# Partial sums in column groups for the low-rank products of a Mamba block

## The chip, the cores and the metric

The kernel runs on one core of one Trainium2 chip. The metric is the device time of one execution in microseconds, from launch to end. All data are fp32.

## The reference

Two layers over x of 128 sequences, 64 steps, 256 features, both conditioned on a vector per sequence. The first is a linear attention (softmax over q's features and over k's steps, k'v per head, then FiLM, SiLU and a projection), added to x. The second is a Mamba block, whose steps are taken in the order of a permutation. The part that matters here:

```
xz = h @ W_in; xm, z = split(xz)            # 256 -> 2 x 512
xm = silu(conv over 4 steps(xm))
xdbl = xm @ W_xp                            # 512 -> 64 + 16 + 16
dtr, Bm, Cm = split(xdbl)
dt = softplus(dtr @ W_dt + b_dt)            # 64 -> 512
A = -exp(A_log)                             # 512 x 16
per step:  hst = hst * exp(dt * A) + (dt * xm) * B      # 512 x 16 for each sequence
           y = sum over the 16 states of hst * C
y = (y + xm * D) * silu(z);  out = x + gate * (y @ W_out)
```

## The kernel before

It has two phases. The attention runs first over 64 tiles of 128 tokens and writes its output and the normalised rows to memory. Then comes the Mamba phase, which takes most of the time. It goes over 16 chunks of T = 4 steps; the 128 sequences lie on the partitions of the state, and on the columns (4 steps x 128 sequences = 512) of all that is kept with its features on the partitions.

**The scan.** A chunk has 64 items, one for each of 16 states n and 4 steps t, in blocks of eight. For an item, ScalarE (ACT in the profile) makes the decay exp(dt * A) in four passes, each for two steps (`make_decay`, L632); TensorE (PE) transposes it with four 128-column transposes into one of four banks (`turn_decay`, L527); VectorE (DVE) multiplies the bank by the state (`keep_state`, L742) and adds dt * x * B (`feed_state`, L752), two items at a time; GpSimd (POOL), and for every fourth state ACT, multiply the new state by C (`scale_state`, L452 and L675); TensorE transposes that and sums it into y (`sum_state`, L537).

**Slots.** Each engine has its own queue, written in advance: in slot i (0 to 63) TensorE turns item i + 2, does its side jobs and sums item i - 5. It may turn an item only when DVE has fed the item four before, and only when ACT has made that item's decays. ACT makes in slots 8b to 8b+7 the decays of the next block, two passes in a slot: those of item 42 in slots 36 and 37, those of item 43 in slots 38 and 39.

**Side jobs.** Beside the scan of chunk c the engines prepare chunk c + 1. `SLOTS` says in which slots TensorE does the pieces of each job (`fill`, L553): h (transposes of the rows), u and z (products with W_in), dtr (64 outputs), dt0 to dt3 (each 128 of the 512 outputs of W_dt), bc (B and C, 32 outputs, with the sequences on the partitions), x (transposes of dt * x), out0 and out1 (products with W_out of this and the last chunk). Two banks take turns as their target. ACT moves each result to SBUF in the slot behind its last piece (`move`, L635), in order with its decays. For dt it makes three passes (L654, L656, L670), and in the second slot after dt3's last it makes one Ln over all (L704), which needs another function table before and after. From slot 38 GpSimd finishes softplus. The loop body is run 18 times: first without a scan, for chunk 0's side jobs; then 16 times with a scan, of which 15 have the side jobs of a next chunk; a last one only finishes the sums and output products.

**What the change touches.** The lines of dtr, bc and dt in `fill`: dtr has four pieces, one product of 128 rows and 64 columns each, in the slots 22 to 25. bc has four pieces of four products; each takes 128 columns of x as the weights and streams 32 columns of W_xp. dt reads the 64 rows of dtrT. The other lines are the constants before the loop (in `mamba_vector`) and the load of W_dt in the attention phase.

TensorE's fp32 matmuls show as two records each, its transposes as one.

Of the kernel before, what the change touches and what calls it, by code (L numbers as in the profile page):

```python
# [19 lines left out]
ALU = mybir.AluOpType  # L20
ACT = mybir.ActivationFunctionType
# [4 lines left out]
P = 128  # L26
# [31 lines left out]
def build(nc, x, cond, itok, mask, norm_scale, norm_bias, Wq, bq, Wk, bk, Wv, bv,  # L58
# [10 lines left out]
    with ExitStack() as ctx:  # L69
# [9 lines left out]
        order = sb("order", [1, STEPS], dt=I32)  # L79
        w_in = sb("w_in", [P, FB, 2 * DI])  # L80
        w_xp = sb("w_xp", [P, CB, DTR + 2 * DS])
        w_dt = sb("w_dt", [DTR, DI])
        w_out = sb("w_out", [P, CB, D])
        d_diag = sb("d_diag", [P, CB, P])
        decay_rate = sb("decay_rate", [P, CB, DS])
# [65 lines left out]
        hT = sb("hT", [P, FB, TOK], ssm_mem)  # L151
        raw = sb("raw", [P, CB, (TAPS - 1) * P + TOK], ssm_mem)
        tmp = sb("tmp", [P, CB, TOK], ssm_mem)
        dtrT = sb("dtrT", [DTR, TOK], ssm_mem)
        xs, dtT, dtx, zs = ([None, None] for _ in range(4))
        for par in range(2):
            xs[par] = sb(f"xs{par}", [P, CB, TOK], ssm_mem)
# [2 lines left out]
            zs[par] = sb(f"zs{par}", [P, CB, TOK], ssm_mem)  # L160
        bc = sb("bc", [P, 2, T, 2 * DS], ssm_mem)
        tap = sb("tap", [P, TOK], ssm_mem)
        decay = sb("decay", [P, 2, GROUP, CB, HTOK], ssm_mem)
        scaled = sb("scaled", [P, RING, DI], ssm_mem)
        state = sb("state", [P, DS, DI], ssm_mem)
# [54 lines left out]
        def attention_iterations(eng, iteration):  # L220

            for j in range(TILES + STAGES - 1):
# [35 lines left out]


        JOBS = ("h0 h1 u0 u1 u2 u3 out1 z0 z1 z2 z3 "  # L260
                "dtr dt0 dt1 dt2 dt3 bc out0 x0 x1 x2 x3").split()

        SLOTS = dict(zip(JOBS, ((0,), (1,), (3, 4), (5, 6), (7, 8), (9, 10), (11, 12, 13),
                                (14, 15), (16, 17), (18, 19), (20, 21),
                                (22, 23, 24, 25), (27,), (29,), (31,), (33,), (35, 36, 37, 38),
                                (42, 43, 44), (48,), (50,), (52,), (54,))))

        POOL_TAPS = [(m, k) for m in (0, 1) for k in range(TAPS - 1)]
# [248 lines left out]
        def mamba_tensor(pe):  # L517
# [35 lines left out]
            def fill(c, par, job, piece):  # L553

                pieces = len(SLOTS[job])
                side = side_of(c, job)
                if piece == 0:
                    side_free(pe, c, job)
                kind, k = (job[:-1], int(job[-1])) if job[-1].isdigit() else (job, 0)
                if kind == "out":  # L560
                    of, z = (c, par) if k == 0 else (c - 1, 1 - par)
                    if piece == 0:
                        pe.wait_ge(s_gated, of * T + 2 * k + 2)
                    both = [(q, m) for q in range(2) for m in range(CB)]
                    for q, m in both[piece * 3:piece * 3 + 3]:
                        t = 2 * k + q
                        mm = pe.matmul(side[:, q * D:(q + 1) * D], zs[z][:, m, t * P:(t + 1) * P], w_out[:, m, :],  # L567
                                       start=(m == 0), stop=(m == CB - 1))
                elif kind == "z":
                    mm = pe.matmul(side[:, :], w_in[:, piece, DI + k * P:DI + (k + 1) * P], hT[:, piece, :],  # L570
                                   start=(piece == 0), stop=(piece == FB - 1))
                elif kind == "h":
                    pe.wait_ge(s_modulated, (c + 2) * 2)
                    for t in range(T):
                        mm = pe.transpose(side[:, t * P:(t + 1) * P], xg[:, t, k * P:(k + 1) * P], ident[:, :])
                elif kind == "u":
                    if piece == 0:
                        moved(pe, c, "h1")
                    mm = pe.matmul(side[:, :], w_in[:, piece, k * P:(k + 1) * P], hT[:, piece, :],  # L579
                                   start=(piece == 0), stop=(piece == FB - 1))  # L580
                elif kind == "dtr":
                    pe.wait_ge(s_xs, (c + 1) * CB + piece + 1)
                    m = X_ORDER[piece]
                    mm = pe.matmul(side[0:DTR, :], w_xp[:, m, 0:DTR], xs[1 - par][:, m, :],
                                   start=(piece == 0), stop=(piece == CB - 1))
                elif kind == "bc":
                    t = piece
                    for m in range(CB):
                        mm = pe.matmul(side[:, t * 2 * DS:(t + 1) * 2 * DS], xs[1 - par][:, m, t * P:(t + 1) * P],
                                       w_xp[:, m, DTR:DTR + 2 * DS], start=(m == 0), stop=(m == CB - 1))  # L590
                elif kind == "dt":
                    moved(pe, c, "dtr")
                    mm = pe.matmul(side[:, :], w_dt[:, k * P:(k + 1) * P], dtrT[:, :], start=True, stop=True)
                elif kind == "x":
                    pe.wait_ge(s_dtxT, (c + 2) * CB)
                    for m in range(CB):
                        mm = pe.transpose(side[:, m * P:(m + 1) * P], tmp[:, m, k * P:(k + 1) * P], ident[:, :])
                if piece == pieces - 1:
                    mm.then_inc(s_side_filled, 1)
# [19 lines left out]

        def mamba_scalar(act):  # L620
            attention_over(act)
            act.wait_ge(s_ssm_w, 16 * 6)
            act.activation(decay_rate[:, :, :], decay_rate[:, :, :], ACT.Exp).then_inc(s_prep_a, 1)
            act.wait_ge(s_prep, 1)

# [9 lines left out]
            def move(c, par, job):  # L635

                filled(act, c, job)
                side = side_of(c, job)
                kind, k = (job[:-1], int(job[-1])) if job[-1].isdigit() else (job, 0)
                if kind == "z":  # L640
                    ins = act.activation(zs[1 - par][:, k, :], side[:, :], ACT.Copy)  # L641
                elif kind == "h":
                    ins = act.activation(hT[:, k, :], side[:, :], ACT.Copy)  # L643
                elif kind == "u":
                    if k == 0:
                        act.wait_ge(s_carried, c + 2)
                    ins = act.activation(raw[:, k, (TAPS - 1) * P:], side[:, :], ACT.Copy)
                elif kind == "dtr":
                    ins = act.activation(dtrT[:, :], side[0:DTR, :], ACT.Copy)
                elif kind == "bc":  # L650
                    ins = act.activation(bc[:, 1 - par, :, :].rearrange("p a b -> p (a b)"),
                                         side[:, 0:T * 2 * DS], ACT.Copy)
                elif kind == "dt":
                    act.activation(dtT[1 - par][:, k, :], side[:, :], ACT.Relu, bias=dt_bias[:, k:k + 1])  # L654
                    act.wait_ge(s_xs, (c + 2) * CB)
                    ins = act.activation(tmp[:, k, :], side[:, :], ACT.Abs, bias=dt_bias[:, k:k + 1])  # L656
                elif kind == "x":
                    ins = act.activation(dtx[1 - par][:, k, :], side[:, :], ACT.Copy)
                ins.then_inc(s_side_moved[side_turn(c, job)[0]], 1)
                if kind == "u":  # L660

                    moved(act, c, job)
                    if k == 0:
                        reached(act, s_skip, c * T)
                    act.activation(xs[1 - par][:, k, :], raw[:, k, (TAPS - 1) * P:], ACT.Identity,  # L665
                                   scale=taps[:, k, TAPS - 1:TAPS], bias=conv_bias[:, k:k + 1]).then_inc(s_tap0, 1)
                if kind == "dt":

                    moved(act, c, job)
                    act.activation(tmp[:, k, :], tmp[:, k, :], ACT.Exp, scale=-1.0).then_inc(s_softexp, 1)  # L670
# [48 lines left out]
        def mamba_vector(ve):  # L719
            attention_over(ve)  # L720

            ve.wait_ge(s_ssm_w, 16 * 6)
            ve.tensor_scalar(w_xp[:, :, 0:DTR], w_xp[:, :, 0:DTR], 0.5, None, ALU.mult).then_inc(s_step, 1)
            ve.tensor_scalar(w_xp[:, :, DTR:DTR + DS], w_xp[:, :, DTR:DTR + DS], 0.25, None, ALU.mult)\
                .then_inc(s_step, 1)
# [1 line left out]
            for m in range(CB):  # L727
                ve.tensor_scalar(d_diag[:, m, :], ident[:, :], d_col[:, m:m + 1], 0.5, ALU.mult, ALU.mult)\
                    .then_inc(s_step, 1)
            ve.wait_ge(s_prep_a, 1)  # L730
            ve.tensor_scalar(decay_rate[:, :, :], decay_rate[:, :, :], -1.0, None, ALU.mult).then_inc(s_step, 1)
            ve.memset(state[:, :, :], 0.0).then_inc(s_step, 1)
            ve.wait_ge(s_step, 19 + 9)
            ve.sem_inc(s_prep, 1)

            def keep_state(c, i):
# [80 lines left out]
        def _(sp):  # L817
# [30 lines left out]
            def iteration(j, stages):  # L848
# [13 lines left out]
                if j == 3:  # L862
                    for dst, src in ((w_in[:, :, :], W_in), (w_xp[:, :, :], W_xp), (w_out[:, :, :], W_out)):
                        sp.dma_start(dst, src.rearrange("(c p) n -> p c n", p=P)).then_inc(s_ssm_w, 16)
                    sp.dma_start(w_dt[:, :], W_dt).then_inc(s_ssm_w, 16)
                    sp.dma_start(decay_rate[:, :, :], A_log.rearrange("(c p) n -> p c n", p=P)).then_inc(s_ssm_w, 16)
                    sp.dma_start(taps[:, :, :], conv_w.rearrange("(c p) o k -> p c (o k)", p=P)).then_inc(s_ssm_w, 16)

# [426 lines left out]
```

## Time and profile before

| | |
|---|---|
| median of 3 runs | 2334.24 us (2333.4 to 2334.27) |
| the profiled execution: time | 2334.89 us |
| its span | 2333.1 us |
| mean granted TensorE clock | 0.965 |
| busy share of the span | PE 88%, PEld 68%, DVE 84%, ACT 72%, POOL 70% |
| L632 ACT decays | 2048 passes, 866.5 us |
| L742 DVE, both forms | 1024 passes, 681.1 us |
| L752 DVE, both forms | 1024 passes, 713.7 us |
| L584 PE dtr | 128 records, 68.8 us |
| L589 PE bc | 512 records, 65.6 us |
| L593 PE dt | 128 records, 74.6 us |

PE is TensorE's matmuls, PEld its weight loads. A matmul's record includes its way through the array, so records overlap: the distance between starts says what a matmul costs the queue. In a timeline a row merges successive instructions of one kind; "[0.76 <-PE bank L593]" is idle time before the row and what ended it. In a table of windows the columns are the window, its length, the busy time of PE, PEld, DVE, ACT and POOL (or of the one engine asked for) with the number of instructions as (x682), PE's granted clock (1.00 is 2.4 GHz), the DMA share and GB/s.

### The profile page before, as it was taken

Reading aid. Unit: us, or ns where it says so; the run is one execution under the profiler, and the core shown is the slowest. Engines: PE = TensorE matmul, PEld = TensorE weight load, DVE = VectorE, ACT = ScalarE, POOL = GpSimd, SP = SyncE. Lnnn points to the kernel's source line nnn. Section 1 sums busy time; section 2 is a strip of 40 time slices with the busy share of each in tenths; the row PEclk is TensorE's granted clock in tenths of the full one; section 3 lists DMA queues with packets and bytes.
Section 4 is the critical chain, followed back from the end, with each engine's and each line's share of the span. In section 5 each row is a group of like instructions: output and inputs, shape, how many; then the busy total and the mean of one; then the engine's idle time right before and its main releaser. Section 6 shows DMA issues by size and latency. Waiting matters only on the chain. (4 is left out here: it accounts for less than half of the span.)

```text
span 2333.1 us, 44474 instructions
## 1 busy us (share of the span) xinstructions
PE 2051.4 (88%) x13497; PEld 1579.0 (68%) x13497; DVE 1969.4 (84%) x3686; ACT 1688.3 (72%) x3652; POOL 1635.2 (70%) x1800
## 2 busy tenths in 40 slices
PE   4899999995699999999999999999999999999870
PEld 3566666662467777777777777777777778777760
DVE  2788888884299898989889898989989898988983
ACT  0455555552688888898888879898888979888840
POOL 2799999985667676776767677776767677676530
PEclk8999999996699999999999999999999999999995
DMA  5122212211000000000000000000000000000218
GB/s 142 39 64 64 64 62 63 62 49 36 10 1 19 6 15 6 15 15 6 15 5 19 6 15 8 13 15 6 20 6 15 6 15 15 6 6 6 95 69 288
DMA packets 71471, 80.75 MB, mean 35 GB/s; under 512 B 12227, under 2 KB 63619, under 8 KB 69188
## 3 DMA queue, kind: packets, MB, share of 16 engines
q1 hardware_dynamic: 66052, 69.52, 9.3%
q10 hardware_dynamic: 5184, 8.39, 1.0%
q8 instruction: 112, 1.84, 0.3%
q14 instruction: 123, 1.01, 0.1%
HBM read 44.33 MB, written 33.55 MB: 33 GB/s over the span
## 5 line engine op out<-in xcount | busy, mean ns | idle before, releaser
L632 ACT ACTIVATE decay<-dtT,decay_rate 128x256 f32<-128x256 f32 x2048 | 866.5, 495 | 0.2
L527 PE MATMUL bank<-ident,decay 128*128 128x128 f32 x4096 | 622.4, 275 | 101.6 <-ACT decay L632 56.0
L537 PEld LDWEIGHTS bank<-ident,scaled 128*128 128x128 f32 x4096 | 486.2, 142 | 231.6 <-issue 193.1
L537 PE MATMUL bank<-ident,scaled 128*128 128x128 f32 x4096 | 622.8, 275 | 1.5 <-POOL scaled L452 1.4
L527 PEld LDWEIGHTS bank<-ident,decay 128*128 128x128 f32 x4096 | 471.7, 141 | 143.7 <-ACT decay L632 103.7
L452 POOL TENSOR_SCALAR scaled<-state,bc 128x512 f32<-128x512 f32 x384 | 278.2, 730 | 255.9 <-DVE state L752 209.3
L742 DVE TENSOR_TENSOR bank<-bank,state 128x512 f32<-128x512 f32 x512 | 340.8, 691 | 117.7 <-PE bank L527 111.5
L452 POOL TENSOR_SCALAR scaled<-fresh,bc 128x512 f32<-128x512 f32 x384 | 273.5, 717 | 235.0 <-DVE fresh L752 214.3
L742 DVE TENSOR_TENSOR bank<-bank,fresh 128x512 f32<-128x512 f32 x512 | 340.3, 690 | 58.9 <-PE bank L527 55.4
L752 DVE SCALAR_TENSOR_TENSOR fresh<-dtx,bc,bank 128x512 f32<-128x512 f32 x512 | 356.9, 737 | 0.0
L752 DVE SCALAR_TENSOR_TENSOR state<-dtx,bc,bank 128x512 f32<-128x512 f32 x512 | 356.8, 737 | 0.0
L1067 ACT ACTIVATE kT<-kT 128x256 f32<-128x256 f32 x64 | 26.6, 416 | 218.0 <-DVE kT L1231 218.0
L579 PE MATMUL bank<-hT,w_in 128*128 128x512 f32 x256 | 132.8, 606 | 10.5 <-ACT hT L643 10.5
L675 ACT ACTIVATE scaled<-state,bc 128x512 f32<-128x512 f32 x128 | 91.7, 716 | 59.7 <-DVE state L752 59.7
L468 POOL TENSOR_TENSOR xs<-xs,tap 128x512 f32<-128x512 f32 x96 | 129.4, 1348 | 4.3
L570 PE MATMUL bank<-hT,w_in 128*128 128x512 f32 x256 | 130.1, 594 | 1.4 <-ACT zs L641 1.4
L1003 PE MATMUL bank<-w_qv,xnT 128*128 128x512 f32 x256 | 130.8, 635 | 0.0
L567 PE MATMUL bank<-w_out,zs 128*128 128x256 f32 x512 | 126.2, 380 | 0.9 <-DVE zs L761 0.9
L798 DVE SCALAR_TENSOR_TENSOR xs<-raw,taps,xs 128x512 f32<-128x512 f32 x96 | 100.8, 1077 | 14.9 <-ACT xs L665 11.7
L993 PE MATMUL bank<-xnT,w_k 128*128 128x128 f32 x512 | 76.0, 293 | 38.1 <-ACT xnT L1086 38.1
L464 POOL TENSOR_SCALAR tap<-raw,taps 128x512 f32<-128x512 f32 x96 | 96.2, 1002 | 9.3 <-ACT xs L665 8.3
L675 ACT ACTIVATE scaled<-fresh,bc 128x512 f32<-128x512 f32 x128 | 90.8, 710 | 13.5 <-DVE fresh L752 13.4
(139 smaller groups left out, 3617.0 us busy)
## 6 DMA issues: line engine op xcount, KB each, us to landing
xt<-in_x_dram SPq DMA_DIRECT2D x64, 128.0 KB, 2.2
resid<-x SPq DMA_DIRECT2D x64, 128.0 KB, 1.8
normed<-xh SPq DMA_DIRECT2D x64, 128.0 KB, 1.7
xg<-normed SPq DMA_DIRECT2D x64, 128.0 KB, 2.1
ssm_out<-yo SPq DMA_DIRECT2D x32, 256.0 KB, 2.0
fin_r<-resid SPq DMA_DIRECT2D x8, 1024.0 KB, 13.2
mask_bc<-in_mask_BxS_ik_dram SPq DMA_DIRECT2D x64, 64.0 KB, 2.9
fin_y<-ssm_out SPq DMA_DIRECT2D x32, 128.0 KB, 3.0
```

Of the source, the lines that this page charges most:

```text
L452: gp.tensor_scalar(dst, h, cn, 1.0, ALU.mult, ALU.mult).then_inc(s_scaled_p, 1)
L468: gp.tensor_tensor(x, x, tap[:, :], ALU.add).then_inc(s_tapadd, 1)
L527: mm = pe.transpose(dec_bank[i % DECAY_BANKS][:, m * P:(m + 1) * P], decay[:, i // BLOCK % 2, n % GROUP, m, t % HALF * P:(t % HALF + 1) * ...
L537: mm = pe.matmul(y_bank[t % HALF][:, m * P:(m + 1) * P], scaled[:, i % RING, m * P:(m + 1) * P], ident[:, :], is_transpose=True, start=Fal ...
L567: mm = pe.matmul(side[:, q * D:(q + 1) * D], zs[z][:, m, t * P:(t + 1) * P], w_out[:, m, :], start=(m == 0), stop=(m == CB - 1))
L570: mm = pe.matmul(side[:, :], w_in[:, piece, DI + k * P:DI + (k + 1) * P], hT[:, piece, :], start=(piece == 0), stop=(piece == FB - 1))
L579: mm = pe.matmul(side[:, :], w_in[:, piece, k * P:(k + 1) * P], hT[:, piece, :], start=(piece == 0), stop=(piece == FB - 1))
L632: act.activation(decay[:, block % 2, e // CB, m, :], dtT[par][:, m, half * HTOK:(half + 1) * HTOK], ACT.Exp, scale=decay_rate[:, m, n:n + ...
L675: act.activation(dst, h, ACT.Copy, scale=cn).then_inc(s_scaled_a, 1)
L742: ve.tensor_tensor(dec_bank[i % DECAY_BANKS][:, :], dec_bank[i % DECAY_BANKS][:, :], h, ALU.mult)\
L752: ve.scalar_tensor_tensor(state_of(n, t), dtx[par][:, t, :], bc[:, par, t, n:n + 1], dec_bank[i % DECAY_BANKS][:, :], ALU.mult, ALU.add).t ...
L1003: mm = pe.matmul(b_qvp[:, :], xnT[:, k % 2, c, :], w_qv[:, c, :], start=(c == 0), stop=(c == FB - 1))
```

## The change

dtr is now made in two pieces of two products. The two products of a piece, each over 128 of the 512 features, go to the partitions 0 to 63 and 64 to 127 of the bank: these are two partial sums, each over 256 features. dtrT holds both, W_dt is loaded twice, one copy below the other, and dt's product over 128 rows adds the partial sums. B and C are made in the same way in two steps. A new job, bcT, makes four partial sums, one for each 128 features, on the partitions 32g to 32g+31, with the four steps' sequences on the columns, in two pieces of two products. ACT moves it to bcT in one pass. Then bc has two pieces of two products: each takes 128 columns of bcT as the weights and streams eye_sum, a 128x32 stack of four identities, which adds the partial sums and turns them. The slots of dtr, dt and bc are shifted: dt0 starts at slot 28 instead of 27.

```diff
-        w_dt = sb("w_dt", [DTR, DI])
+        w_dt = sb("w_dt", [P, DI])
+        eye_sum = sb("eye_sum", [P, 2 * DS])
...
-        dtrT = sb("dtrT", [DTR, TOK], ssm_mem)
+        dtrT = sb("dtrT", [P, TOK], ssm_mem)
...
+        bcT = sb("bcT", [P, TOK], ssm_mem)
...
-                "dtr dt0 dt1 dt2 dt3 bc out0 x0 x1 x2 x3").split()
+                "dtr bcT dt0 dt1 dt2 dt3 bc out0 x0 x1 x2 x3").split()
...
-                                (22, 23, 24, 25), (27,), (29,), (31,), (33,), (35, 36, 37, 38),
+                                (23, 25), (26, 27), (28,), (30,), (32,), (34,), (36, 37),
...
                 elif kind == "dtr":
-                    pe.wait_ge(s_xs, (c + 1) * CB + piece + 1)
-                    m = X_ORDER[piece]
-                    mm = pe.matmul(side[0:DTR, :], w_xp[:, m, 0:DTR], xs[1 - par][:, m, :],
-                                   start=(piece == 0), stop=(piece == CB - 1))
+                    pe.wait_ge(s_xs, (c + 1) * CB + 2 * piece + 2)
+                    for g in range(P // DTR):
+                        m = X_ORDER[2 * piece + g]
+                        mm = pe.matmul(side[g * DTR:(g + 1) * DTR, :], w_xp[:, m, 0:DTR], xs[1 - par][:, m, :],
+                                       start=(piece == 0), stop=(piece == pieces - 1), skip_group_check=True)
+                elif kind == "bcT":
+                    for g in (2 * piece, 2 * piece + 1):
+                        mm = pe.matmul(side[g * 2 * DS:(g + 1) * 2 * DS, :], w_xp[:, g, DTR:DTR + 2 * DS],
+                                       xs[1 - par][:, g, :], start=True, stop=True, tile_position=(0, g * 2 * DS))
                 elif kind == "bc":
-                    t = piece
-                    for m in range(CB):
-                        mm = pe.matmul(side[:, t * 2 * DS:(t + 1) * 2 * DS], xs[1 - par][:, m, t * P:(t + 1) * P],
-                                       w_xp[:, m, DTR:DTR + 2 * DS], start=(m == 0), stop=(m == CB - 1))
+                    if piece == 0:
+                        moved(pe, c, "bcT")
+                    for t in (2 * piece, 2 * piece + 1):
+                        mm = pe.matmul(side[:, t * 2 * DS:(t + 1) * 2 * DS], bcT[:, t * P:(t + 1) * P], eye_sum[:, :],
+                                       start=True, stop=True)
...
-                    ins = act.activation(dtrT[:, :], side[0:DTR, :], ACT.Copy)
+                    ins = act.activation(dtrT[:, :], side[:, :], ACT.Copy)
+                elif kind == "bcT":
+                    ins = act.activation(bcT[:, :], side[:, :], ACT.Copy)
...
+            ve.tensor_reduce(eye_sum[:, :], ident[:, :].rearrange("p (g e) -> p e g", e=2 * DS), AX.X, ALU.add)\
+                .then_inc(s_step, 1)
...
-                    sp.dma_start(w_dt[:, :], W_dt).then_inc(s_ssm_w, 16)
+                    for g in range(P // DTR):
+                        sp.dma_start(w_dt[g * DTR:(g + 1) * DTR, :], W_dt).then_inc(s_ssm_w, 16)
```

## Rows read from the trace of the kernel before

**Rows 1.** Windows, all engines: one chunk; slots with convolution; before the loop.

```profile
1390.02:1493.89 103.87, 97.98 (x682) 78.26 (x681) 94.58 (x145) 89.18 (x185) 73.99 (x80) 1.00 0.04 12
1370.00:1386.00 16.00, 15.82 (x96) 11.91 (x95) 15.79 (x23) 11.99 (x27) 12.09 (x12) 1.00 0.05 18
586.00:590.00 4.00, 3.28 (x4) 1.16 (x4) 0.00 (x0) 1.78 (x3) 2.77 (x2) 0.50 0.00 0
```

**Rows 2.** Timeline, DVE, two pairs of items.

```profile
1392.86 1.28 DVE L742 TENSOR_TENSOR bank<-bank,state 128x512 f32<-128x512 f32 x2
...
1395.37 0.69 DVE L742 TENSOR_TENSOR bank<-bank,state 128x512 f32<-128x512 f32 x1
```

**Rows 3.** Timeline, PE, slots 20 to 35: start, length, instructions.

```profile
1386.46 1.02 PE L570 MATMUL bank<-hT,w_in 128*128 128x512 f32 x2
1387.32 0.60 PE L537 MATMUL bank<-ident,scaled 128*128 128x128 f32 x4
1387.76 0.60 PE L527 MATMUL bank<-ident,decay 128*128 128x128 f32 x4
...
1389.49 0.60 PE L527 MATMUL bank<-ident,decay 128*128 128x128 f32 x4
1390.02 1.07 PE L584 MATMUL bank<-xs,w_xp 128*64 128x512 f32 x2
...
1391.52 0.60 PE L527 MATMUL bank<-ident,decay 128*128 128x128 f32 x4
...
1399.00 1.12 PE L593 MATMUL bank<-dtrT,w_dt 64*128 64x512 f32 x2
...
1410.70 0.98 PE L589 MATMUL bank<-w_xp,xs 128*128 128x32 f32 x8
1411.51 0.64 PE L537 MATMUL bank<-ident,scaled 128*128 128x128 f32 x4
```

**Rows 4.** Windows, ACT alone, dt0's first pass to slot 37's decays.

```profile
1400.16:1420.49 20.33, 20.14 (x36) 1.00 0.01 2
```

**Rows 5.** Timeline, ACT, slots 26 to 40.

```profile
1393.60 0.89 ACT L632 ACTIVATE decay<-dtT,decay_rate 128x256 f32<-128x256 f32 x2
1397.21 0.59 ACT L649 ACTIVATE dtrT<-bank 64x512 f32<-64x512 f32 x1 [2.72 <-PE bank L584]
1397.70 1.69 ACT L632 ACTIVATE decay<-dtT,decay_rate 128x256 f32<-128x256 f32 x4
1400.16 0.69 ACT L654 ACTIVATE dtT<-bank,col 128x512 f32<-128x512 f32 x1 [0.76 <-PE bank L593]
...
1418.87 1.71 ACT L632 ACTIVATE decay<-dtT,decay_rate 128x256 f32<-128x256 f32 x4
1420.48 0.71 ACT L675 ACTIVATE scaled<-fresh,bc 128x512 f32<-128x512 f32 x1
1421.10 1.69 ACT L632 ACTIVATE decay<-dtT,decay_rate 128x256 f32<-128x256 f32 x4
1422.70 0.25 ACT L651 ACTIVATE bc<-bank 128x128 f32<-128x128 f32 x1
1422.85 1.69 ACT L632 ACTIVATE decay<-dtT,decay_rate 128x256 f32<-128x256 f32 x4
```

**Rows 6.** Timeline, PE, the turns of slots 40 and 41.

```profile
1420.63 0.66 PE L527 MATMUL bank<-ident,decay 128*128 128x128 f32 x4 [1.56 <-ACT decay L632]
...
1422.84 0.66 PE L527 MATMUL bank<-ident,decay 128*128 128x128 f32 x4 [0.22 <-ACT decay L632]
```

**Rows 7.** Timeline, PE: products in 64-column halves, attention and first chunk.

```profile
301.46 0.66 PE L1012 MATMUL bank<-attnT,kq 128*64 128x128 f32 x8
302.05 0.44 PE L1022 MATMUL bank<-ident,kT 128*128 128x128 f32 x2
...
579.16 2.79 PE L584 MATMUL bank<-xs,w_xp 128*64 128x512 f32 x6 [1.24 <-ACT zs L641]
```

**Rows 8.** Timeline, dt's products and ACT's first pass, before the loop.

```profile
586.72 7.29 PE L593 MATMUL bank<-dtrT,w_dt 64*128 64x512 f32 x8 [0.77 <-ACT dtrT L649]
...
588.80 0.69 ACT L654 ACTIVATE dtT<-bank,col 128x512 f32<-128x512 f32 x1 [2.22 <-PE bank L593]
```

More of the change, by code:

```diff
@@ L621, in mamba_scalar @@
             attention_over(act)
-            act.wait_ge(s_ssm_w, 16 * 6)
+            act.wait_ge(s_ssm_w, 16 * 7)
             act.activation(decay_rate[:, :, :], decay_rate[:, :, :], ACT.Exp).then_inc(s_prep_a, 1)
@@ L720, in mamba_vector @@
             attention_over(ve)
-            ve.wait_ge(s_ssm_w, 16 * 6)
+            ve.wait_ge(s_ssm_w, 16 * 7)
             ve.tensor_scalar(w_xp[:, :, 0:DTR], w_xp[:, :, 0:DTR], 0.5, None, ALU.mult).then_inc(s_step, 1)
@@ L732, in mamba_vector @@
             ve.memset(state[:, :, :], 0.0).then_inc(s_step, 1)
-            ve.wait_ge(s_step, 19 + 9)
+            ve.wait_ge(s_step, 19 + 10)
             ve.sem_inc(s_prep, 1)
```

## The prediction

> **What bounds the kernel now.** I read the windows of the trace first, then the timelines of the engines one by one. In steady state one chunk (four time steps, one turn of the loop) takes 103.87 us, and in it DVE is busy 94.6, ACT 89.2 and TensorE's busy row shows 98.0 [rows 1]. No engine bounds the whole chunk, so the chunk has to be read by stretch. In 1370 to 1386, the slots in which DVE also has its share of the convolution, DVE is busy 15.79 of 16.00 [rows 1]: DVE bounds. DVE's pace with nothing beside it is two items in 2.51 us (1392.86 to 1395.37) [rows 2]. A slot of TensorE with no job beside it costs 0.87: the sum took 0.44 (1387.32 to 1387.76), and the turn is the same four 128-column transposes [rows 3]. So TensorE is faster than DVE wherever it has no job, and slower where it has a job in each slot: from slot 20 on it falls behind DVE's pace, and by slot 25 DVE has eaten the lead that four decay banks allow. Then ACT: it waits 2.72 us for the dtr product, 0.76 more for the first dt product, and starts dt0's passes at 1400.16 [rows 5]. From there to 1420.49 it is busy 20.14 of 20.33 us [rows 4], and TensorE, at slot 40, waits 1.56 us for decays that ACT has not made, and 0.22 at slot 41 [rows 6]. So the chain that sets the chunk goes: DVE to slot 20, TensorE from there to dt0's fill, ACT to the decays of slots 37 and 39, TensorE's output products, and DVE again. The changed jobs lie on its second and third link.
>
> **TensorE's side jobs.** Before, per chunk: a dtr slot runs from 1389.49 to 1391.52, 2.03 us, so its piece costs 2.03 - 0.87 = 1.16 [rows 3]. That is 0.30 over the two records of z at 0.86 (1386.46 to 1387.32) [rows 3], though it streams the same 512 columns twice: a price for entering and leaving the 64-column form. A dt piece has the same form of cost over 64 rows; its two records show 1.12 us where dtr's show 1.07 [rows 3], so 1.16 + 0.04 = 1.20. A bc piece costs 0.81 (1410.70 to 1411.51) and some 0.04 in the load behind it, 0.85 [rows 3]. Four of each: 4.64 + 4.80 + 3.40 = 12.84.
>
> After: dt reads 128 rows and should cost what z costs, 4 x 0.86 = 3.44. bc has 16 matmul records a chunk in place of 32; half of 3.40 is 1.70, but it has only four products where there were sixteen, so eight records: 8 x 0.10 = 0.8, with the exits 0.9. dtr has two pieces of two products, bcT two pieces of two. Everything hangs on whether the products of one piece run beside each other. If they do, a piece costs the old 1.16 plus a little, 1.17, four of them 4.68. If they don't, each has 0.87 more, 8.2.
>
> The nearest row for this is in the attention stage: eight records of 64 columns, 128 moving, begin at 301.46, and the next instruction starts at 302.05 [rows 7]. That is 0.59 us, where eight 128-column records cost 0.87 (twice 0.44) [rows 3]. There the products come in pairs on the two column halves, as they will here. Records on one half alone don't do this: six of dtr in the first chunk take 2.79 us, that is 5 intervals of 0.44 and a last one [rows 7]. So two halves run beside each other, and the 0.59 contains entry and exit. I take overlap for dtr (measured form, other length) and for bcT's 32-column groups (no row has that form; this is the weakest step). The bounds for the four pieces are 4.68 and 8.2; I take 4.68.
>
> The Trainium skill speaks against this. "TensorE: Matmul & The Clock Gate", section "What overlaps and what doesn't", says that a weight load overlaps a running matmul only when the row group differs, and that matmuls start and end strictly in program order. Here both products use all 128 rows, so by it the pieces would be serial, and the sum would be the 8.2 above. The row at 301.46 doesn't agree with that reading: its two halves use all rows too. The same page's part on packing small matmuls says that three 32-column tiles ran 2.38 times as fast as one after the other; no run here shows 32 columns.
>
> With overlap TensorE's side jobs are 3.44 + 0.9 + 4.68 = 9.02 instead of 12.84: 3.8 us less a chunk.
>
> **What of it reaches the end.** Follow the chain slot by slot. Slot 22 starts at 1389.49 [rows 3]. dtr's pieces are now at slots 23 and 25, bcT's at 26 and 27, dt0 at 28 instead of 27. Slot 25 starts at 1389.49 + 2 x 0.87 + 2.04 = 1393.27, and dtr is filled 1.65 after that (turn 0.44, entry 0.09, two records, the last 0.59 long), at 1394.9 instead of 1397.2. ACT, whose last decays before it began at 1393.6, moves it almost at once. That is the 2.72 us wait gone. But then bcT: slots 25 and 26 cost 2.04 each, so slot 27 starts at 1397.35 and bcT is filled at 1399.0. ACT is free at 1397.0 and waits 2.0 us for it: that is the new wait. Behind it in ACT's queue stand bcT's move (0.49, as dtr's: 1397.21 to 1397.70 [rows 5]), two decays (half of 1418.87 to 1420.48, 0.80), one scaling (1420.48 to 1421.10, 0.62) [rows 5], then dt0: 1399.01 + 0.49 + 0.80 + 0.62 = 1400.92. TensorE fills dt0 at 1399.39 + 1.50 = 1400.89: a dead heat. So dt0 starts at 1400.92, 0.76 later than now.
>
> From dt0's start ACT has 20.33 us of queue up to the decays of slot 37 [rows 4]. Since dt0 is one slot later, the decays and the scaling of slot 29 are already behind it: 20.33 - 0.80 - 0.62 = 18.91. It is done at 1419.83 instead of 1420.49, 0.65 sooner. The move of bc now comes before the decays of slot 39 instead of after, 0.15 (1422.70 to 1422.85) [rows 5]. So the decays of slot 39, which release slot 41 at 1422.84 [rows 6], come 0.50 sooner. TensorE by itself could be at slot 40 near 1415, and would wait there some 5 us for ACT. That is where the 3.8 us go: off the path, into a longer wait for ACT. From slot 41 on nothing is changed, and GpSimd's softplus starts at about the same time (the Ln ends 0.76 - 1.42 + 0.80 = 0.14 later). Would DVE bind instead? In slots 28 to 38 TensorE would now need 2.61 for two slots, DVE 2.51: no.
>
> Without overlap, dt0 would be filled 4 x 0.87 = 3.5 later.
>
> **Once, not per chunk.** In the chunk before the loop TensorE is at the half clock, granted 0.50 [rows 1], 1.2 GHz; it had been idle waiting for the last gate. dt0 to dt3 took 7.29 us for eight records, 0.9 each, behind a wait of 0.77 for dtr's move, and ACT followed at 588.80 [rows 8]. bcT now stands between: two pieces of two overlapped products, four record times of 0.9, less the 0.77 they cover: 2.8 later. At the full clock it would be 4 x 0.43 - 0.77 = 1.0. All that follows (dt, Ln, the x products, the first decays) shifts. I take 2.5. The DVE reduction for eye_sum stands in the setup, at most a 128x512 pass (0.69) [rows 2], mostly beside the load of the first rows: 0 to 0.7, taken as 0. The second w_dt load is one more 128 KB transfer in the attention stage, where no one waits for it: 0.
>
> **The sum.** Fifteen loop bodies have the jobs: 15 x -0.50 = -7.5, and +2.5: -5.0. The profiled execution took 2334.89, the median shown is 2334.24, 0.65 lower: 2334.24 - 5.0 = 2329.2, said as 2329.5 since the dead heat can only go one way.
>
> **Rivals.**
> *The column groups don't overlap* (the side on which it gets slower). Both serial: dt0 filled 3.5 later than 1400.9, at 1404.4, 4.2 later than now, less 1.42, plus 0.15: +3.0 a chunk, with the start 15 x 3.0 + 4 = +49: 2383. Only the 32-column groups serial: +1.75, dt0 at 1402.6, +1.2 a chunk: 2334 + 18 + 3 = 2355. It decides from 0.5 us on: that much more before dt0's fill and the gain is gone. For it: no row has 32 columns, and the skill's rule. Against: rows 7. Chance 0.14.
> *The new wait is dearer than I think*: bcT's slots cost 2.3 to 2.7 instead of 2.04, or ACT comes to bcT later. Each 0.5 is 7.5 us: 2334 to 2342. Chance 0.12.
> *TensorE's saving goes through*: if decays were not what holds slot 40 (say ACT's queue gets shorter because its waits move), up to 3.8 a chunk would come: 2334 - 57 + 2 = 2279, more likely half, 2305. For it: DVE idles 9.3 us in a chunk [rows 1] and mostly for TensorE. Against: ACT's 20.14 of 20.33 [rows 4]. Chance 0.08.
> The forecast, -9 to -1 us: 0.66.
>
> **How the numbers follow.** A measurement of this kernel can tell about 0.2%, 4.7 us, from no change. The forecast's centre lies on that line, so it gives 0.36 to faster and 0.30 to same. With the rivals: faster 0.36 + 0.08 = 0.44; slower 0.14 + 0.08 = 0.22; same 0.34. The range: forecast and the dearer wait, 2319 to 2345, leaves out the serial case and most of the pass-through.
>
> **What would show it.** Records of dtr in the loop: a slot with a dtr or bcT piece 2.04 long (right) or 2.9 (serial). dt records of 0.43 spacing with no gap before or behind. ACT's wait for dtr under 0.6, and a new one of about 2 for bcT. dt0's passes 0.8 later after slot 22's start. TensorE's wait for decays at slot 40 about 5 us where it was 1.56. Period 103.4. The forecast is wrong if the period is under 102.9 or over 103.9.

## The result and the profile after

The changed kernel takes 2353.32 us (median of 4, 2352.3 to 2354.55), the kernel before 2333.82 in the same comparison: ratio 1.0084, interval [1.0067, 1.0102]. It is 0.84% slower; 2329.5 was forecast. TensorE's busy time fell from 2051.4 to 2016.6 us and its mean granted clock from 0.965 to 0.947. The 34.8 us are less than the 15 x 3.8 = 57 that were meant, since what runs at the lower clock is busy for longer.

TensorE's timeline of one chunk of the changed kernel, in the slots of the changed jobs and then at slot 40 (L587 is dtr, L591 bcT, L601 dt, L597 bc; L529, L539 and L550 are L527, L537 and L548 of before):

```profile
1403.62 1.08 PE L587 MATMUL bank<-xs,w_xp 128*64 128x512 f32 x4
1404.63 0.66 PE L539 MATMUL bank<-ident,scaled 128*128 128x128 f32 x4
1405.12 0.60 PE L529 MATMUL bank<-ident,decay 128*128 128x128 f32 x4
1405.65 1.05 PE L591 MATMUL bank<-xs,w_xp 128*32 128x512 f32 x4
...
1407.13 0.60 PE L529 MATMUL bank<-ident,decay 128*128 128x128 f32 x4
...
1409.57 1.02 PE L601 MATMUL bank<-dtrT,w_dt 128*128 128x512 f32 x2
1410.43 0.60 PE L539 MATMUL bank<-ident,scaled 128*128 128x128 f32 x4
...
1424.31 0.60 PE L539 MATMUL bank<-ident,scaled 128*128 128x128 f32 x4
1429.71 1.11 PE L529 MATMUL bank<-ident,decay 128*128 128x128 f32 x4 [4.80 <-ACT decay L640]
1430.62 1.92 PE L550 MATMUL bank<-xs,d_diag 128*128 128x128 f32 x8
1432.32 1.06 PE L539 MATMUL bank<-ident,scaled 128*128 128x128 f32 x4
1433.18 1.06 PE L529 MATMUL bank<-ident,decay 128*128 128x128 f32 x4
```

The upper half is what the prediction wanted [rows 3]: dtr has four records in 1.08 us where it had two in 1.07, a bcT slot lasts 2.01 (1405.12 to 1407.13), dt costs 0.86. The lower half is what it left out. The skip term (L550, the products that add xm * D to y) follows slot 40's turn. In the kernel before it stood here:

```profile
1421.12 1.06 PE L548 MATMUL bank<-xs,d_diag 128*128 128x128 f32 x8
```

The wait at slot 40 is 4.80 us instead of 1.56 [rows 6]. Behind it the turn takes 0.91 us to the start of the skip term where it took 0.49 (1420.63 to 1421.12), and the skip term's eight records show 1.92 us instead of 1.06.

The windows of the changed kernel, columns as in the table of before; the first two are chunks, the others stretches of the chunk of the timeline:

```profile
1044.66:1148.70 104.04, 95.14 (x667) 77.12 (x666) 93.82 (x146) 89.67 (x185) 73.92 (x80) 0.98 0.04 11
...
1253.67:1359.34 105.67, 96.41 (x666) 78.39 (x665) 93.82 (x146) 89.65 (x185) 73.93 (x80) 0.97 0.04 11
1405.65:1424.30 18.65, 18.65 (x137) 14.70 (x137) 17.99 (x30) 16.68 (x36) 12.67 (x13) 1.00 0.00 0
1424.90:1429.71 4.81, 0.01 (x1) 0.00 (x1) 2.58 (x5) 4.77 (x6) 2.44 (x3) 0.86 0.02 5
1429.71:1435.49 5.78, 5.78 (x29) 5.78 (x30) 1.91 (x3) 5.78 (x15) 4.24 (x5) 0.52 0.00 1
1435.49:1440.00 4.51, 4.51 (x31) 4.10 (x30) 3.40 (x6) 4.51 (x12) 3.78 (x4) 1.00 0.00 0
```

TensorE works 18.65 of 18.65 us at the full clock, 2.4 GHz, then stands idle for 4.80, in which the mean granted clock is 0.86: the fall comes before the wait is over. Then it works 5.78 us without a gap at a granted clock of 0.52, nearly all of it at 1.2 GHz, until the full clock is back. The period, from a chunk's transposes of h to those of the next, was 103.86 to 104.22 us before, but for a first one of 102.57; now it is 104.0 to 105.7.

ACT's timeline of the same chunk:

```profile
1403.37 0.89 ACT L640 ACTIVATE decay<-dtT,decay_rate 128x256 f32<-128x256 f32 x2
1404.75 0.60 ACT L657 ACTIVATE dtrT<-bank 128x512 f32<-128x512 f32 x1 [0.49 <-PE bank L587]
1405.24 1.69 ACT L640 ACTIVATE decay<-dtT,decay_rate 128x256 f32<-128x256 f32 x4
1408.76 0.60 ACT L659 ACTIVATE bcT<-bank 128x512 f32<-128x512 f32 x1 [1.82 <-PE bank L591]
...
1410.66 0.67 ACT L664 ACTIVATE dtT<-bank,col 128x512 f32<-128x512 f32 x1
...
1428.75 0.91 ACT L640 ACTIVATE decay<-dtT,decay_rate 128x256 f32<-128x256 f32 x2
1429.56 0.71 ACT L685 ACTIVATE scaled<-fresh,bc 128x512 f32<-128x512 f32 x1
```

From the move of dtr to that of bcT are 4.01 us (predicted 2 x 2.04 = 4.08), on to dt0 1.90 (1.91), on to the end of slot 37's decays 18.90 (18.91).

### The profile page after: what moved, and what is told of

The parts are those of the page before. It is cut to its first block and busy times, and to the rows that moved or that the text cites. A ratio compares the mean times of both kernels' runs of the same rounds, so it can differ in the third digit from the quotient of the medians.

```text
span 2352.8 us, 43996 instructions
## 1 busy us (share of the span) xinstructions
PE 2016.6 (86%) x13241; PEld 1570.0 (67%) x13241; DVE 1958.7 (83%) x3687; ACT 1696.1 (72%) x3668; POOL 1633.1 (69%) x1800
## 5 line engine op out<-in xcount | busy, mean ns | idle before, releaser
L529 PE MATMUL bank<-ident,decay 128*128 128x128 f32 x4096 | 636.1, 279 | 146.3 <-ACT decay L640 106.9
L539 PEld LDWEIGHTS bank<-ident,scaled 128*128 128x128 f32 x4096 | 499.6, 144 | 219.2 <-issue 179.5
L539 PE MATMUL bank<-ident,scaled 128*128 128x128 f32 x4096 | 628.1, 277 | 1.5 <-POOL scaled L454 1.4
L529 PEld LDWEIGHTS bank<-ident,decay 128*128 128x128 f32 x4096 | 483.5, 144 | 185.6 <-ACT decay L640 144.7
L477 POOL TENSOR_TENSOR dtT<-dtT,tmp 128x512 f32<-128x512 f32 x64 | 81.4, 1272 | 45.1 <-ACT tmp L714 45.1
```

What stands on the lines that cost most here:

```text
L529: mm = pe.transpose(dec_bank[i % DECAY_BANKS][:, m * P:(m + 1) * P], decay[:, i // BLOCK % 2, n % GROUP, m, t % HALF * P:(t % HALF + 1) * ...
L539: mm = pe.matmul(y_bank[t % HALF][:, m * P:(m + 1) * P], scaled[:, i % RING, m * P:(m + 1) * P], ident[:, :], is_transpose=True, start=Fal ...
```

## The experiments

Theory A: the change did to ACT's chain what was predicted, but the wait it left TensorE lets the clock fall, and the slots behind it pay more than the 0.5 us won. Rival B: the new job costs ACT or DVE more than was worked out. Rival C: TensorE's time is what counts, and the order of the jobs or DVE's own work took the gain. A fall is a drop of the granted clock from 1.00 to 0.50. The kernel before took 2332.7 us in the comparisons of e1 to e4 and 2335.2 in the others; each ratio is to the one of its own comparison.

**e1: the changed kernel with work put into the idle time.**

```diff
                             fill(c, par, job, SLOTS[job].index(i))
+                    if scan and pre and i == 39:
+                        side_free(pe, c, "out0")
+                        for k in range(4):
+                            pe.matmul(side_of(c, "out0")[:, :], w_in[:, 0, 0:P], hT[:, 0, :], start=True, stop=True)
```

> The changed kernel with four more 128x512 products (3.47 us) on TensorE in slot 39 of each chunk, into a bank that is free then; their result is used by no one. Theory A (the clock): TensorE's 4.79 us of idle time before slot 40's turn lets the clock fall to 1.2 GHz, and the slots behind it pay. The filler cuts the idle time to 1.3 us, the granted clock stays 1.00 in the loop, slot 41 starts when ACT's decays are ready, the period is 103.4 us where the changed kernel has 104.0 to 105.7, and the time is 2328 (2324 to 2333): more work, less time. Rival B (the new job costs ACT or DVE more than was worked out, the clock is a bystander): the time stays at 2353 or gets longer.

Measured: 2329.17 us, ratio 0.9978 [0.9965, 0.9991] to the kernel before. TensorE's timeline and the windows of a chunk:

```profile
1412.93 3.60 PE L624 MATMUL bank<-hT,w_in 128*128 128x512 f32 x8
...
1418.32 0.66 PE L529 MATMUL bank<-ident,decay 128*128 128x128 f32 x4 [1.35 <-ACT decay L644]
1418.81 1.06 PE L550 MATMUL bank<-xs,d_diag 128*128 128x128 f32 x8
1419.70 0.60 PE L539 MATMUL bank<-ident,scaled 128*128 128x128 f32 x4
1420.68 0.66 PE L529 MATMUL bank<-ident,decay 128*128 128x128 f32 x4 [0.38 <-ACT decay L644]
```

```profile
1347.97:1451.28 103.31, 97.50 (x675) 77.27 (x673) 93.77 (x146) 89.67 (x185) 73.81 (x80) 1.00 0.04 12
```

TensorE has 3.4 us more to do in each chunk, and the kernel is 24 us faster than the changed one; 23.8 of them lie in the 14 periods from chunk 0 to chunk 14 (1445.8 us against 1469.6). The period of 103.31 is the 103.4 that the slot-by-slot count gave without a fall of the clock. Without the filler's 3.43 (1412.93 to 1416.36) TensorE is busy 94.07 of it, 3.9 less than before [rows 1], as the 3.8 of the prediction. ACT and DVE have the work of the changed kernel (89.67 and 93.77 busy against 89.67 and 93.82), which refutes B.

**e2: the kernel before with a part of the work taken out.**

```diff
                     t = piece
-                    for m in range(CB):
+                    for m in (0,):
...
-                                       w_xp[:, m, DTR:DTR + 2 * DS], start=(m == 0), stop=(m == CB - 1))
+                                       w_xp[:, m, DTR:DTR + 2 * DS], start=True, stop=True)
```

> The kernel before, with only one of the four products in each bc piece (B and C are summed over 128 features instead of 512, so the result is another one): 0.65 us less in each of slots 35 to 38, nothing else moved. Theory A (the clock): ACT still sets slot 40's turn, TensorE's wait there grows from 1.56 to about 4.1 us, the clock falls in each chunk, and the kernel gets slower though work was only taken away: 2345 to 2362. Rival C (TensorE's time counts, and what the change lost is due to the order of the jobs): 2334 or less, down to 2295.

Measured: 2360.72 us, ratio 1.0113 [1.0086, 1.014]. Its TensorE timeline at slot 40, and its windows:

```profile
1432.74 1.11 PE L527 MATMUL bank<-ident,decay 128*128 128x128 f32 x4 [4.24 <-ACT decay L632]
1433.64 1.91 PE L548 MATMUL bank<-xs,d_diag 128*128 128x128 f32 x8
1435.35 1.06 PE L537 MATMUL bank<-ident,scaled 128*128 128x128 f32 x4
```

```profile
1361.68:1467.30 105.62, 97.28 (x658) 77.79 (x657) 94.42 (x146) 89.16 (x184) 73.87 (x80) 0.97 0.03 11
1432.74:1438.00 5.26, 5.26 (x28) 5.26 (x29) 1.40 (x3) 5.26 (x14) 3.44 (x4) 0.56 0.01 3
```

Twelve products a chunk less, the jobs in their old order, and 28 us slower, which refutes C as well (2334 or less). This kernel has nothing of the change, so such a loss needs neither bcT nor the new order, only the longer wait. With e1 this shows the cause from both sides.

**e3: the changed kernel with out0 moved into the idle time.**

```diff
-                                (42, 43, 44), (48,), (50,), (52,), (54,))))
+                                (38, 39, 40), (48,), (50,), (52,), (54,))))
```

> The changed kernel with out0's three pieces in slots 38, 39 and 40 instead of 42, 43 and 44: real work of 2.6 us in the idle time. Theory A: the wait at slot 40 falls to about 2.2 us, the clock stays up in most chunks, and slots 42 to 44 lose 3.5 us of TensorE's queue; ACT's decays then hold DVE back at slots 48 to 50, so that of it 1.3 us a chunk remain against the kernel before: 2315 (2304 to 2325). Rival B: about 2350, with the period over 104.5. If out0's wait for the gate of DVE stalls TensorE in slot 38, there is a row with idle time ended by DVE before the first product of out0.

Measured: 2312.81 us, ratio 0.9909 [0.9878, 0.9939]. The wait at slot 40 is 1.76 us and no fall follows it; its first product waits 0.20 for DVE's gate. But there is a wait at slot 48 now, 1.71 us for GpSimd's softplus, and behind that one the clock falls in 12 of 15:

```profile
1408.28 0.66 PE L529 MATMUL bank<-ident,decay 128*128 128x128 f32 x4 [1.76 <-ACT decay L640]
...
1420.45 1.09 PE L605 MATMUL bank<-ident,tmp 128*128 128x128 f32 x4 [1.71 <-POOL tmp L480]
1421.33 1.06 PE L539 MATMUL bank<-ident,scaled 128*128 128x128 f32 x4
```

The first was followed by the full clock and the second by the half one, at nearly the same length. A little before the second stands a wait of 0.57 for DVE, but the three chunks without a fall have waits of 1.70 to 1.72 at slot 48 too. So the length of one wait alone doesn't tell what follows it. The expectation had named ACT's decays as what would bind at slot 48; it was the softplus.

**e4: the part for dtr and dt alone.** No bcT job; eye_sum is still built, but nothing reads it. The lines of bc in `fill` are again those of before, and the lines of bcT are left out.

```diff
-                "dtr bcT dt0 dt1 dt2 dt3 bc out0 x0 x1 x2 x3").split()
+                "dtr dt0 dt1 dt2 dt3 bc out0 x0 x1 x2 x3").split()
...
-                                (23, 25), (26, 27), (28,), (30,), (32,), (34,), (36, 37),
+                                (23, 25), (27,), (29,), (31,), (33,), (35, 36, 37, 38),
...
```

> dtr's two column halves and dt over 128 rows alone: no bcT, bc as before in slots 35 to 38, dt0 to dt3 in their old slots 27, 29, 31, 33, dtr in 23 and 25. Theory A with the chain of slots: dtr and dt0 are filled 2.3 and 2.5 us earlier, ACT starts dt0 2.5 sooner and has nothing more to do, so the decays of slots 37 and 39 come 2.5 sooner; TensorE waits about 2.6 us at slot 40. If the clock stays up: period 101.4, time 2298. If it falls: up to 2320. In either case bcT's slots ahead of dt0 are what took the gain of the change. Rival C (the gain was never there, since DVE bounds the chunk at 94.6 us of work): 2325 to 2335.

Measured: 2308.2 us, ratio 0.9896 [0.9868, 0.9924]. Of the six chunks without a fall four take 101.4 to 101.6 (101.4 expected) and two 102.0; those with one take 102.6 to 103.05. TensorE waits 2.23 us at slot 40, and the clock fell behind that in 9 of 15:

```profile
1403.49 1.11 PE L529 MATMUL bank<-ident,decay 128*128 128x128 f32 x4 [2.23 <-ACT decay L635]
1404.39 1.91 PE L550 MATMUL bank<-xs,d_diag 128*128 128x128 f32 x8
```

ACT's first pass of dt0 starts 8.24 us behind slot 22's turn here, where it was 10.67 before and is 11.40 in the changed kernel. So the other half of the change was good, and bcT's two slots ahead of dt0 took most of it: with the clock up, a chunk takes 101.5 here and 103.3 with bcT (e1), against 103.87 before. C is refuted here too.

**e6 and e9: this with out0 early**, in slots 38 to 40 (e6) or 39 to 41 (e9). The edit is that of e3 on top of e4.

> dtr's halves and dt over 128 rows alone (2308 us), with out0 in slots 38, 39 and 40 as well, where TensorE idles 2.23 us and the clock fell in most chunks. Theory A: out0's 2.6 us fill the wait at slot 40, the clock stays up there, and slots 42 to 44 are free of it: period 100.8 instead of 101.5 to 103.1, time 2287 (2283 to 2300). Rival C (DVE's own work or ACT's decays bound it already): 2300 or more.

> As the kernel with dtr's halves alone and out0 early, but out0 in slots 39, 40 and 41. TensorE's wait at slot 40 is then 2.23 - 1.3 = 0.9 us, and slots 40 and 41 are 2.2 us longer behind the point at which ACT releases them. Theory A: slot 42 comes later than in the other by up to 0.9, so 2290 (2285 to 2304), with the clock up in all chunks. If the time is lower than the other's, out0's wait for DVE's gate in slot 38 was what cost there.

Measured: e6 2285.02 us, ratio 0.9787 [0.9771, 0.9804]; e9 2284.23, ratio 0.9783 [0.9767, 0.9799]. These are the fastest, 2.1 to 2.2% under the kernel before; the two can't be told apart, and e9 lies just under its range. e6's chunks mostly take 100.16 or 100.9: the clock still falls in 7 of 15, behind a wait of 1.7 us at slot 48. e9's are nearly all 100.46, as in this window:

```profile
1327.27:1427.73 100.46, 94.30 (x682) 78.13 (x681) 93.50 (x146) 88.94 (x184) 73.86 (x80) 1.00 0.04 12
```

e9's chunk is 0.3 longer than e6's where the clock stays up, and e9 gets that back where e6's falls. DVE is busy 93.50 of 100.46. e9's wait at slot 48 is 1.6 us, and the clock stays up behind it in all 15. The expectation would have put a gain of e9 down to a wait of out0 for DVE in slot 38 of e6; e6 shows no such wait.

**e7: out0 early in the kernel before.** The edit of e3 on the kernel before.

> The kernel before with out0 in slots 38, 39 and 40 and nothing else. TensorE had only 1.56 us of idle time there, so slot 40 comes 1 us later than ACT's decays, and slots 42 to 44 are 3.5 us shorter: DVE's item 47 comes 0.6 sooner. Theory A: 2324 (2318 to 2334), so that the move of out0 alone is worth little, and what the other kernels with it gain is TensorE's saved time in a place where it counts. Rival D (all the gain of the kernels with out0 early is out0's): 2310 or less.

Measured: 2331.82 us, ratio 0.9986 [0.9976, 0.9995]. Chunks take 103.23 (0.64 less, 0.6 expected) or 104.0 where the clock falls behind slot 48:

```profile
1345.72:1449.72 104.00, 99.06 (x682) 80.01 (x681) 94.47 (x146) 88.94 (x184) 74.04 (x80) 0.98 0.03 11
1449.72:1552.96 103.24, 97.60 (x683) 78.34 (x682) 94.29 (x146) 88.93 (x184) 74.07 (x80) 1.00 0.04 12
```

The move itself was sized rightly and the clock forgotten for the second time. The time is 8 us over the expected value; the five falls, 0.77 us each, are 3.9 of them. The stretch from the start of the last chunk to the end is 1.7 longer than in the kernel before (258.1 against 256.4); why, no run shows. D is refuted: out0's move gives 0.14% here and 1.1% on top of e4 (2308.2 to 2285.0), where TensorE waited 2.23 us for ACT at slot 40.

**e8: all of bcT in one slot, and out0 early.**

```diff
-                                (23, 25), (26, 27), (28,), (30,), (32,), (34,), (36, 37),
-                                (42, 43, 44), (48,), (50,), (52,), (54,))))
+                                (23, 25), (26,), (27,), (29,), (31,), (33,), (36, 37),
+                                (38, 39, 40), (48,), (50,), (52,), (54,))))
...
-                    for g in (2 * piece, 2 * piece + 1):
+                    for g in range(CB):
```

> The changed kernel with all four products of bcT in one piece in slot 26, dt0 to dt3 back in slots 27, 29, 31 and 33, and out0 in 38, 39 and 40. Theory A (four column groups run beside each other as two do): slot 26 lasts 2.04, dt0 starts 2.1 us sooner than in the changed kernel, the decays of slot 37 come 0.65 sooner than with out0 moved alone (2312.8): 2303 (2298 to 2312). If four groups go two by two, slot 26 lasts 2.9, and the time is near 2312.

Measured: 2300.4 us, ratio 0.9853 [0.9837, 0.9869]. The timeline shows eight records in the time of four:

```profile
1378.28 1.07 PE L591 MATMUL bank<-xs,w_xp 128*32 128x512 f32 x8
1379.28 0.66 PE L539 MATMUL bank<-ident,scaled 128*128 128x128 f32 x4
1379.77 0.60 PE L529 MATMUL bank<-ident,decay 128*128 128x128 f32 x4
```

The four column groups run beside each other. A bcT slot lasts 2.01 where one without a job lasts 0.87, so splitting bcT over two slots, as the change does, pays 1.14 us twice for nothing. In e8 dt0's first pass on ACT starts 9.38 us behind slot 22's turn, where the changed kernel has 11.40 and e6, which leaves bc alone, 8.23. So bcT still costs dt0 the length of its piece, and e8 is slower than e6.

## Why the prediction was wrong

*What bounds the kernel now*: right. TensorE waits for ACT's decays at slot 40 in the kernel before and in the changed one, in e1, e2 and e4. With out0 early another link shows behind it, the wait at slot 48 for GpSimd's softplus (1.6 to 1.7 us in e3 and e6 to e9).

*TensorE's side jobs*: right. The weakest step, overlap of 32-column groups, held with two (the changed kernel) and four (e8). The row of the attention was read rightly too, though the products there don't take turns on the two halves: in the kernel two on one half stand ahead of two on the other. The serial rival, at 0.14, named 2355 for one of its cases, and the time is 2353.3. That is chance: the records overlap (1405.65, four in 1.05 us). Someone who had looked at the time alone would have taken the wrong cause.

*What of it reaches the end*: here it failed, behind the sentence "TensorE by itself could be at slot 40 near 1415, and would wait there some 5 us for ACT." The wait was right (4.80 us), and so was what led to it: dt0's first pass starts 11.40 us behind slot 22's turn (predicted 11.43) and slot 40's turn 30.45 behind it (30.49). The step that failed is the next one, "From slot 41 on nothing is changed": it put the price of the longer idle time at nothing and gave the slots behind the wait their old durations. At half the clock slot 40 takes 3.47 us (1429.71 to 1433.18) in place of the 1.8 that its turn, skip term and sum need, and slot 41 and the first of 42 are slow too. In the mildest chunk only slot 40's turn and skip term are:

```profile
1115.03 1.11 PE L529 MATMUL bank<-ident,decay 128*128 128x128 f32 x4 [4.79 <-ACT decay L640]
1115.94 1.91 PE L550 MATMUL bank<-xs,d_diag 128*128 128x128 f32 x8
1117.64 0.67 PE L539 MATMUL bank<-ident,scaled 128*128 128x128 f32 x4
1118.15 0.60 PE L529 MATMUL bank<-ident,decay 128*128 128x128 f32 x4
```

Slot 41 starts 3.12 behind slot 40; ACT would have released it 2.35 behind (2.36 in e1, 1418.32 to 1420.68). So 0.77 is lost, 0.5 was won, which makes 104.1; such chunks take 104.0 to 104.1. In the worst, slots 40 to 42 are slow and it is 105.6. The one of 105.67 has 0.3 in it that the kernel before pays in the same chunk too (104.22 where its others take 103.87). Over the 14 periods from chunk 0's transposes to chunk 14's the changed kernel takes 16.2 us more (1469.6 against 1453.5). That, some 2 us for the last, and 1.5 us at the start of the loop make the 19.5. So the sum's term of 15 x -0.50 = -7.5 measured about +1.2 a chunk; with the clock up (e1) it is the -0.5 that was forecast.

The rows to see it by stood in the prediction. It read the granted clock of 0.50 for the chunk before the loop [rows 1], wrote that TensorE had been idle before, and even charged for it there. It didn't ask the same question of the idle time that it was about to make itself. "TensorE: Matmul & The Clock Gate" of the Trainium skill, in "HAM oscillation — how this bites in real kernels", describes this for a matmul loop that waits for its DMAs: the waits throttle the array anew each time. The windows above agree, for waits for ACT: 1.00 before the wait and 0.52 behind it. The prediction cited the page for column groups and not for this.

*Once, not per chunk*: +2.5 was wrong. ACT's first dt pass starts at 590.12 instead of 588.80, and all of that is the later start of the loop (559.29 instead of 557.79). The clock rose while the products of bcT ran, and the dt products ran at 1.00, where they had run at 0.50 [rows 1]:

```profile
586.00:590.00 4.00, 4.00 (x15) 0.75 (x12) 0.00 (x0) 1.20 (x2) 3.88 (x2) 0.66 0.00 0
590.00:594.00 4.00, 2.81 (x7) 0.71 (x5) 0.00 (x0) 3.81 (x7) 0.00 (x0) 1.00 0.00 0
```

That bcT raised it is not shown: between 587 and 593 us it rose in every run with the new dtr, also in e4, e6 and e9, which have no bcT, and in none with the old dtr (the kernel before, e2, e7), where it rose only at 624 to 626.

The later start has 0.3 us in it from the reduction for eye_sum (0.35 in the profile), which the prediction took as 0: it stands ahead of the memset of the state, and TensorE's first transposes waited for that memset. The rest is in the attention phase, where this profile is 1.2 us later; the starts of the loop in all the runs lie between 554 and 560, so it is within what runs differ by.

*Rivals*: the pass-through rival is refuted. The dearer wait did not come (a bcT slot lasts 2.01); its sum was also too low by its own terms, since 0.26 to 0.66 us more in each of two slots, 15 times, is 2337 to 2349 and not 2334 to 2342. No rival held that idle time has a price. The rows for it were there: dt's records took 0.9 us at the half clock [rows 8] and 0.43 at the full one, so slot 40's 1.8 us would be some 3.6. Slot 41 would then start 1.2 us later than ACT allows (2.35), which is more than the 0.5 that were won.

## What to carry to other kernels

When an edit takes work from TensorE and the end is set by someone else, write down where its idle time goes, and price the slots behind it at the half clock; if they lie on the chain, fill the wait with work that stands later in its queue. When such a change is slower, a filler of useless products is a cheap test: if more work makes it faster and the granted clock stays up, it was the clock. And split a change before judging it: here one half made the kernel 1.0% faster by itself and 2.1% with out0 moved up, while the whole made it 0.84% slower.

## What the runs showed that was not expected

- Wait and clock in these runs: behind the 1.56 us of the kernel before and 1.35 of e1 the clock stayed up in all 15 bodies; behind 2.23 (e4) it fell in 9 of 15; behind 4.24 (e2) and 4.80 (after) in all. But behind waits of 1.7 at slot 48 it fell in 5 of 15 (e7), 7 (e6, e8) and 12 (e3), though the wait was the same each time, and behind e9's 1.6 in none; behind the waits of 1.76 at slot 40 (e3, e8) in none either. In the first body with a scan TensorE waits 2.4 us for DVE in all ten kernels, and in four of them the clock fell. What tells one wait from the other is open.
- Less work, slower: 12 products of 32 columns fewer in each chunk cost 28 us (e2); four more products of 512 columns saved 24 us (e1 against the changed kernel).
- fp32 products in four 32-column groups, over all 128 rows each, run beside each other: eight records in 1.07 us (e8), two in 1.07 for one group of 64 [rows 3].
- The period took four values in turn in the changed kernel (104.0, 104.9, 105.4, 105.6 and again, but for one place), though each chunk did the same: the half clock ended 2.7 to 3.1, 4.4 to 4.7, 5.4 to 5.5 and 5.9 us behind the start of slot 40's turn.
